# Second chunk's loads without a wait, two selections later, and fourteen identity transposes ahead of the first near step

## The chip, the cores and the metric

The kernel runs on one core of one Trainium2 chip. The metric is the device time of one execution in microseconds (us); lower is better. Engines are named as in the profile: PE (TensorE), PEld (its weight loads), DVE (VectorE), ACT (ScalarE), POOL (GpSimd), SP (SyncE, which here only issues DMAs). SPq and ACTq are the DMA-issuing instructions of SP and ACT.

## The reference

A recommendation tower. For 1024 samples 39 fields are looked up in 39 tables (rows of 16 floats, f32), giving e[b, m, d]. Two layers of a compressed interaction network follow, then three dense layers. Cut to what matters:

```
e = stack([tbl_f[ids[:, f]] for f in range(39)], axis=1)        # (1024, 39, 16)
X0 = Xi = e;  res = []
for W in (W0, W1):                                              # (39*39, 128), (39*128, 128)
    z = einsum('bmd,bnd->bdmn', X0, Xi).reshape(B, D, 39 * mi)
    Xi = einsum('bdp,po->bod', z, W);  res.append(Xi)
h = concat([sum(concat(res, 1), -1), dense_ctx], 1)             # (1024, 272)
h = relu(h @ W_top1 + b_top1);  h = relu(h @ W_top2 + b_top2);  y = h @ W_top3
```

## The kernel before

The batch is cut into 8 tiles of 128 samples, and each tile into 4 chunks of 32 samples by 16 dimensions, 512 columns. Chunks are counted c = 4t + q through the whole run. Each engine runs a program of its own; its order is written out by hand, with tables such as `NEXT_SELECT_AT` that give a (chunk, step) at which a piece of other work is slipped in.

**Getting x.** Of the 39 fields 18 are small tables. In tile 0 and tile 1 they are looked up on the core: `pick_blocks` (PE, L903) multiplies a one-hot matrix by the table and puts three fields into one PSUM bank, and `small_select` (DVE, L425 to L441, four instructions) picks the row of each out of that bank into `rows_sb`. Tile 0 has six such banks, `first_banks`. Of tile 1's six, four are picked early: PE fills `next_banks` = xg_ps, acc0, acc1, top_ps one after the other, ahead of the first chunk. DVE selects the first two before the chunks start, and the other two at steps `NEXT_SELECT_AT` = (0, 3) and (1, 2), that is in chunk 0 and chunk 1. The last two are picked by PE into `wide` at steps (1, 2) and (1, 3) and selected by DVE after step (2, 5). Everything else is gathered by POOL (L392). `turn_rows` (PE, L745) transposes `rows_sb` against the identity `ident_sb` into the four banks `wide`; ACT and DVE copy them to `s_sb`, and each copy raises `s_ready`.

**A chunk.** SP and ACT load shifted copies of x from `s_sb` back into SBUF: `a_sb` in two kinds, n = 0 and n = 1, each in three DMAs (L287), and `b_sb` in three (L292, shifts 1 to 3). For chunk 0 the work is shared: ACT issues two of the a loads of n = 0, b's shift 2 and two of the a loads of n = 1. For chunks 1 to 3 SP issues the a loads of n = 0 and all of b, and ACT those of n = 1 (for chunk 1 ACT waits for three products of chunk 0). There are two buffers of each, for even and odd chunks. DVE makes `near_sb` (L484) and then six products `z_sb` (L506), steps s = 0 to 5; `z_ready` counts them. Of `near_sb` eleven rows per step are carried into the lower part of `z_sb` by a DMA, `load_extra` (SP, L355); chunk 0 has none and uses a separate matmul group instead, `first_near` (PE, L763). PE then weighs the six steps into acc (`weigh`, L778, 4 matmuls each; an f32 matmul shows as two records). Step 0 of a chunk waits for `extra_in`, the landing of that DMA. After step 1 of chunk c PE runs `left_over` (L796, writes `wide`) and `pair_sums` of chunk c - 1 (L820), which waits for `x1g_ready`, written by ACT for chunk 0 (L648) and by DVE (`keep_x1g`, L492) after that. DVE runs `keep_x1g(c - 2)` at the beginning of chunk c.

**SP's order.** Chunk 0's loads; chunk 1's loads, which wait for the first product of chunk 0; part 1 of the weights W1 (`sum_weights`, L361, 10 fields); `load_extra(1)`; then for chunk 2 its loads, W1's part 2, and so on. The wait that the change touches:

```python
wait(sp, z_ready, 1 if c == 1 else STEPS * (c - 1))
```

`wait` does nothing for a value of 0 or less. The loads of chunk c = 1 go to the odd buffers, which nothing has used before.

**After the early part.** At steps (2, 3) and (2, 4) of tile 0 PE transposes tile 1's rows (`turn_s`), ACT copies them to `s_sb`, and SP starts tile 1's loads once all four copies are there. `repeat` (DVE) prepares those rows at step (3, 0), which DVE reaches before PE is at (2, 3).

Of the kernel before, what the change touches and what calls it, by code (L numbers as in the profile page):

```python
# [34 lines left out]
TILE = 128  # L35
# [7 lines left out]
STEPS = len(PAIRED)  # L43
# [33 lines left out]
PICK_AT = [(1, 2), (1, 3), (1, 4), (1, 5)]  # L77
HOT_AT = (0, 3)
SELECT_AT = [(2, 5)] * PARTS
NEXT_SELECT_AT = [(0, 3), (1, 2)]  # L80
REPEAT_AT = (3, 0)
TURN_AT = [[(2, 3), (2, 4)], [(2, 3), (2, 4)]]
DIAGONAL_AT = 1
# [1 line left out]
W1_AT = [(0, 1), (0, 2), (0, 3)]  # L85
W1_PARTS = [0, 8, 18, 28, FIELDS]
EARLY_GAP = 2432
FIRST_BY_ACT = 2

BLOCK = 10  # L90
# [9 lines left out]
def build(nc, ctx_t, ids, small_ids, hot_ids, tables, w0_mn, w0_nm, w1, wt1, wt1_rest, wt2, bt2, wt3,  # L100
# [6 lines left out]
    banks = small // PER_BANK  # L107
# [3 lines left out]
    with ExitStack() as ctx:  # L111
# [13 lines left out]
        ident_sb = sbuf("ident_sb", [128, 128])  # L125
# [54 lines left out]
        acc = [ctx.enter_context(nc.psum_tensor(f"acc{k}", [128, COLS], f32)) for k in range(2)]  # L180

        wide = [ctx.enter_context(nc.psum_tensor(f"wide{k}", [128, COLS], f32)) for k in range(PARTS)]
        xg_ps = ctx.enter_context(nc.psum_tensor("xg_ps", [128, COLS], f32))
        top_ps = ctx.enter_context(nc.psum_tensor("top_ps", [128, COLS], f32))

        first_banks = [*wide, xg_ps, top_ps]
        next_banks = [xg_ps, acc[0], acc[1], top_ps]
        ctx_banks = [[*acc, *wide[0:2]], [*wide[2:4], *acc]]

        first_ids_in = sem("first_ids_in")  # L190
# [56 lines left out]
        def wait(engine, semaphore, value):  # L247

            if value > 0:
                engine.wait_ge(semaphore, value)  # L250
# [47 lines left out]
        @block.sync  # L298
        def _(sp):
            by_sample = ids.rearrange("(t p) f -> p t f", p=TILE)  # L300

            def first_small_ids(t):

                sp.dma_start(small_ids_sb[:, :], small_ids[t:t + 1, :].to_broadcast([128, small * TILE])
                             ).then_inc(small_ids_in, 16)

            sp.dma_start(ids_sb[:, 0, :], by_sample[:, 0, :]).then_inc(first_ids_in, 16)
            first_small_ids(0)
            sp.dma_start(consts_sb[:, :], consts).then_inc(consts_in, 16)
            for f in range(small):  # L310
                sp.dma_start(small_table(f)[:, 0:BLOCK * DIM], tables[f].rearrange("(p h) d -> p (h d)", h=BLOCK)
                             ).then_inc(small_in[f // PER_BANK], 16)
            sp.dma_start(wt1_ctx[:, :], wt1_rest).then_inc(ctx_in, 16)
            sp.dma_start(ctx_sb[:, :], ctx_t).then_inc(ctx_in, 16)
            sp.wait_ge(far_ready, 1)
            first_small_ids(1)
            sp.dma_start(ids_sb[:, 1:, :], by_sample[:, 1:, :]).then_inc(ids_in, 16)
            sp.dma_start(ident_sb[:, :], ident).then_inc(ident_in, 16)
            for weights, dst in ((w0_mn, w0_sb), (w0_nm, w0_other)):
                sp.dma_start(dst[:, :, :], weights.rearrange("(t p) o -> p t o", p=128)).then_inc(w0_in, 16)  # L320
            sp.dma_start(bt2_sb[:, :], bt2).then_inc(bias_in, 16)

            def next_hot_ids(t):

                size = looked_up(t) * TILE
                wait(sp, far_ready, t)
                sp.dma_start(hot_ids_sb[:, 0:size], hot_ids[t - 2:t - 1, 0:size].to_broadcast([128, size])
                             ).then_inc(hot_ids_in, 16)

            def chunk(t, q):  # L330

                c = CHUNKS * t + q
                if c > 1 and q != 1:
                    load_extra(c - 1)
                if q == 0:
                    sp.wait_ge(s_ready, 4 * (t + 1))
                wait(sp, z_ready, 1 if c == 1 else STEPS * (c - 1))
                for j in range(len(TURNS)):
                    if c or j == 2:
                        load_turned(sp, t, q, 0, j)  # L340
                for shift in SHIFTS[1:]:
                    if c or shift != FIRST_BY_ACT:
                        load_shifted(sp, t, q, shift)
                if c and q == 0:
                    load_extra(c)
                for j in range(len(TURNS)):
                    if c >= CHUNKS or c == j == 0:
                        load_turned(sp, t, q, 1, j)

            def load_extra(c):  # L350

                sp.wait_ge(near_ready, c + 1)
                wait(sp, w0_done, STEPS * (c - 1))
                slots = slice(c % 2 * STEPS, (c % 2 + 1) * STEPS)
                sp.dma_start(z_sb[STACK:, slots, :],  # L355
                             near_sb[LEFT:, :]).then_inc(extra_in[c % 2], 16)

            def sum_weights(k):

                m = slice(W1_PARTS[k], W1_PARTS[k + 1])  # L360
                sp.dma_start(w1_sb[:, m, :], w1.rearrange("(m n) o -> n m o", n=OUT)[:, m, :]).then_inc(w1_in[k], 16)  # L361

            def top_weights():

                sp.dma_start(wt1_sb[:, :, :], wt1.rearrange("(c p) h -> p c h", p=128)).then_inc(top_in, 16)
                sp.dma_start(wt2_sb[:, :, :], wt2.rearrange("(c p) h -> p c h", p=128)).then_inc(top_in, 16)
                sp.dma_start(wt3_sb[:, :], wt3).then_inc(top_in, 16)

            sum_weights(0)
            for t, q in every_chunk:  # L370
                chunk(t, q)
                if (t, q) in W1_AT:
                    sum_weights(1 + W1_AT.index((t, q)))
                if (t, q) == (0, 3):
                    top_weights()
                if (t, q) == (0, 3) or t and q == 2 and t + 2 < TILES:
                    next_hot_ids(t + 2)
            load_extra(CHUNKS * TILES - 1)
            sp.wait_ge(last_y_ready, 1)
            sp.dma_start(out, y_sb[:, :, :].rearrange("p j b -> p (j b)")).then_inc(stored, 16)  # L380
            sp.wait_ge(stored, 16)
# [358 lines left out]
        def _(pe):  # L740
# [26 lines left out]
            def weigh(c, s):  # L767

                pe.wait_ge(z_ready, STEPS * c + s + 1)
                if s == 0:  # L770
                    wait(pe, extra_in[c % 2], 16 * ((c + 1) // 2))
                    wait(pe, x1g_ready, c - 1)
                    if c == 1:
                        pe.wait_ge(block_masked, banks + next_banks.index(acc[c]) + 1)
                slot = c % 2 * STEPS + s
                rows = slice(0, 128 if c else STACK)
                for g in range(GROUPS):
                    last = nc.tensor.matmul(acc[c % 2][:, g * OUT:(g + 1) * OUT],  # L778
                                            z_sb[rows, slot, g * 128:(g + 1) * 128], w0_sb[rows, s, :],
                                            start=(c > 0 and s == 0 and g == 0),  # L780
                                            stop=(s == STEPS - 1 and g == GROUPS - 1))
                last.then_inc(w0_done, 1)

            def left_over(c):

                t, q = divmod(c - 1, CHUNKS)
                pe.wait_ge(squares_ready, GROUPS * c)
                wait(pe, left_ready, PARTS * (c - 1))
                wait(pe, g_ready, PARTS * (c - 1))
                if q == 1 and t + 1 < TILES:  # L790
                    pe.wait_ge(block_masked, banks_before(t + 2))
                if q == 2 and t + 1 < TILES:
                    pe.wait_ge(s_ready, 4 * (t + 2))
                for g in range(GROUPS):
                    part = slice(g * PART, (g + 1) * PART)
                    last = nc.tensor.matmul(wide[g][:, SUMS:SUMS + OUT], squares_sb[part, c % 2, :],  # L796
                                            w0_sb[part, STEPS, :], start=True, stop=True)
                last.then_inc(left_done, 1)
# [99 lines left out]
            def pick_blocks(t, k, bank):  # L898

                hot = hot_sb if t > 1 else early_hot  # L900
                for j in range(PER_BANK):
                    f = k * PER_BANK + j
                    last = nc.tensor.matmul(bank[:, j * WIDTH:(j + 1) * WIDTH],  # L903
                                            hot[0:lines[f], f * TILE:(f + 1) * TILE], small_table(f),
                                            start=True, stop=True)
                last.then_inc(blocks_picked, 1)
# [50 lines left out]
                turn_rows(0, n)  # L957
            pe.wait_ge(hot_ready, 2)
            for k in range(PICKED_FIRST + PICKED_NEXT):
                pick_blocks(1, k, next_banks[k])  # L960
            pe.wait_ge(w0_folded, 1)
            pe.wait_ge(mask_set, 2 * GROUPS)
            first_near()
# [103 lines left out]
```

## Time and profile before

| what | value |
|---|---|
| median of 3 runs | 433.8 us (433.0 to 434.97) |
| the profiled execution, its time | 430.35 us |
| the profiled execution, its span | 428.5 us |
| mean granted TensorE clock | 0.972 |
| PE busy | 386.4 us, 90% of the span |
| DVE / ACT / POOL busy | 57% / 41% / 61% |

Span is the time from the first to the last instruction. Times inside the trace count from the start of the span, and all of the trace is one execution, which was 3.45 us quicker than the median of the runs. The page divides the span into 40 slices of 10.7 us. The granted clock is a share of 2.4 GHz: 1.00 is that, 0.50 is 1.2 GHz. An idle time in brackets names the work whose end released the instruction, as inferred from semaphores; where an instruction waited for several, the one named may be an old one.

### The profile page before, as it was taken

How to read it: one execution, taken by the hardware profiler on the slowest of the kernel's cores; microseconds unless marked ns; L12 is line 12 of the kernel's file. 1: busy time of each engine (PE TensorE's matmuls, PEld its weight loads, DVE VectorE, ACT ScalarE, POOL GpSimd, SP SyncE). 2: the span in 40 equal slices, each digit the busy share in tenths (PEclk: the TensorE clock that was granted, in tenths of full speed). 3: DMA queues.
4: the chain of work that ended last, by engine and by line, in shares of the span. 5: the costliest groups of instructions: out<-in, count | busy, mean ns of one | idle time of the engine just before them, and what ended most of it. 6: DMA issues, size and time to landing. Idle time of an engine off the chain costs nothing.

```text
span 428.5 us, 10424 instructions
## 1 busy us (share of the span) xinstructions
PE 386.4 (90%) x4150; PEld 370.4 (86%) x4150; DVE 244.4 (57%) x415; ACT 174.7 (41%) x471; POOL 260.5 (61%) x241
## 2 busy tenths in 40 slices
PE   0816959888999999999999999999999999989987
PEld 0706959787899999999999999999999999979986
DVE  0767778366936863668447763778266935724111
ACT  3051114555243535444543535363436354533311
POOL 5778778877788887877877877777777200000000
PEclk9968589999999999999999999999999999999999
DMA  5873698656526641556155724563355315430000
GB/s 167 237 181 108 169 231 242 204 153 179 135 73 177 181 132 31 180 159 182 21 151 169 191 55 131 155 192 86 88 169 159 111 34 181 156 121 15 2 0 2
DMA packets 45695, 56.90 MB, mean 133 GB/s; under 512 B 9796, under 2 KB 23471, under 8 KB 45390
## 3 DMA queue, kind: packets, MB, share of 16 engines
q1 hardware_dynamic: 37255, 52.99, 41.1%
q0 software_dynamic: 7584, 1.96, 4.4%
q10 hardware_dynamic: 806, 1.28, 1.2%
q8 instruction: 33, 0.54, 0.5%
q14 instruction: 17, 0.13, 0.1%
HBM read 13.66 MB, written 0.00 MB: 32 GB/s over the span
## 4 chain that ended last, share of the span: by engine, by line
PE 74%; SPq 6%; POOL 5%; DMA 4%; issue 4%; ACT 3%; DVE 3%; ACTq 0%; DVEq 0%
PE acc L778 33%; PE top_ps L837 14%; PE wide L820 6%; POOL rows_sb L392 5%; PE wide L745 4%; SPq L287 4%; PE top_ps L861 3%; PE wide L796 3%; PE wide L903 2%; SPq L292 2%; PE xg_ps L837 2%; PE xg_ps L807 2%; PE top_ps L851 2%; DMA a_sb<-s_sb 2%; ACT squares_sb L678 2%
## 5 line engine op out<-in xcount | busy, mean ns | idle before, releaser
L392 POOL DMA_INDIRECT rows_sb<-in_tbl,ids_sb x237 | 260.3, 1098 | 74.2 <-issue 71.9
L778 PE MATMUL acc<-w_sb,z_sb 128*128 128x128 f32 (+1 forms) x1536 | 202.7, 281 | 8.7 <-DVE z_sb L506 6.6
L778 PEld LDWEIGHTS acc<-w_sb,z_sb 128*128 128x128 f32 (+1 forms) x1536 | 187.8, 196 | 11.9 <-DVE z_sb L506 7.5
L642 ACT COPY g_sb<-wide 128x320 f32<-128x320 f32 x124 | 90.0, 733 | 159.1 <-PE wide L820 159.1
L506 DVE TENSOR_TENSOR z_sb<-b_sb,a_sb 117x512 f32<-117x512 f32 x192 | 125.4, 686 | 46.9 <-DMA b_sb<-s_sb 32.5
L837 PE MATMUL top_ps<-g_sb,w_sb 128*128 128x128 f32 x546 | 72.7, 278 | 1.6 <-ACT y_sb L668 1.6
L837 PEld LDWEIGHTS top_ps<-g_sb,w_sb 128*128 128x128 f32 x546 | 66.0, 192 | 2.9 <-ACT y_sb L668 1.8
L492 DVE TENSOR_TENSOR x1g_sb<-acc,left_sb 128x512 f32<-128x512 f32 x31 | 21.3, 688 | 55.6 <-PE acc L778 55.2
L678 ACT ACTIVATE squares_sb<-s_sb 32x128 f32<-32x128 f32 x124 | 37.9, 306 | 15.6 <-issue 13.3
L634 ACT COPY left_sb<-wide 128x128 f32<-128x128 f32 x124 | 40.8, 329 | 0.0
L820 PE MATMUL wide<-xd_sb,x1g_sb 32*128 32x80 f32 x1024 | 33.4, 267 | 1.4 <-DVE x1g_sb L492 1.4
L820 PEld LDWEIGHTS wide<-xd_sb,x1g_sb 32*128 32x128 f32 x1024 | 31.8, 188 | 1.9 <-DVE x1g_sb L492 1.7
L484 DVE TENSOR_TENSOR near_sb<-s_sb,a_sb 78x512 f32<-78x512 f32 x32 | 21.8, 682 | 19.5 <-DMA a_sb<-s_sb 19.5
L745 PE MATMUL wide<-ident_sb,rows_sb 128*120 128x128 f32 x128 | 18.2, 291 | 7.5 <-DVE rows_sb L459 7.5
L441 DVE TENSOR_REDUCE rows_sb<-block_sb 128x48 f32<-128x480 f32 x25 | 24.2, 968 | 0.9
L745 PEld LDWEIGHTS wide<-ident_sb,rows_sb 128*120 128x120 f32 x128 | 16.6, 186 | 8.3 <-issue 8.3
L629 ACT COPY s_sb<-wide 120x512 f32<-120x512 f32 x30 | 16.3, 593 | 15.6 <-PE wide L745 15.6
L515 DVE TENSOR_TENSOR xd_sb<-xg_ps,consts_sb 128x624 f32<-128x624 f32 x16 | 12.9, 805 | 14.2 <-PE wide L820 14.1
L903 PE MATMUL wide<-hot_tables,early_hot 125*128 125x161 f32 (+1 forms) x18 | 5.2, 484 | 12.6 <-DVE early_hot L415 12.6
L796 PE MATMUL wide<-w_sb,squares_sb 32*128 32x128 f32 x248 | 15.9, 327 | 0.7
L903 PEld LDWEIGHTS wide<-hot_tables,early_hot 125*128 125x128 f32 (+1 forms) x18 | 4.8, 333 | 12.6 <-DVE early_hot L415 12.6
L861 PE MATMUL top_ps<-h_sb,wt_sb 128*128 128x128 f32 x112 | 14.8, 275 | 0.0
(89 smaller groups left out, 251.6 us busy)
## 6 DMA issues: line engine op xcount, KB each, us to landing
b_sb<-s_sb SPq DMA_DIRECT2D x95, 234.0 KB
a_sb<-s_sb SPq DMA_DIRECT2D x179, 78.0 KB
z_sb<-near_sb SPq DMA_DIRECT2D x31, 132.0 KB
rows_sb<-in_tbl,ids_sb POOLq DMA_INDIRECT x237
small_ids_sb<-in_small_ids SPq DMA_DIRECT2D x2, 1152.0 KB, 7.3
hot_ids_sb<-in_hot_ids SPq DMA_DIRECT2D x5, 384.0 KB
w_sb<-in_w SPq DMA_DIRECT2D x2, 640.0 KB
wt_sb<-in_wt SPq DMA_DIRECT2D x2, 512.0 KB
```

The costliest lines, as they stand in the source:

```text
L392: nc.gpsimd.indirect_dma_start(rows_sb[:, u, f * DIM:(f + 1) * DIM], None, tables[f], bass.IndirectOffsetOnAxis(ap=ids_sb[:, t, f:f + 1], ...
L441: nc.vector.tensor_reduce(rows_sb[:, t % 2, fields.start * DIM:fields.stop * DIM].rearrange("p (f d) -> p f d", d=DIM), block_sb[:, :, :, ...
L506: nc.vector.tensor_tensor(z_sb[0:STACK, c % 2 * STEPS + s, :], b_sb[:, q % 2, shift - 1, :], a_sb[:, q % 2, n, :], ALU.mult).then_inc(z_re ...
L634: nc.scalar.copy(left_sb[:, r * OUT:(r + 1) * OUT], wide[r][:, SUMS:SUMS + OUT]).then_inc(left_ready, 1)
L642: nc.scalar.copy(kept_samples(c - 1)[:, r], summed(r)).then_inc(g_ready, 1)
L678: nc.scalar.activation(squares_sb[g * PART:(g + 1) * PART, c % 2, :], x, ACT.Square).then_inc(squares_ready, 1)
L745: last = nc.tensor.transpose(wide[n][0:HEIGHT, k * TILE:(k + 1) * TILE], rows[:, DS * n + k, :], ident_sb[:, :])
L778: last = nc.tensor.matmul(acc[c % 2][:, g * OUT:(g + 1) * OUT], z_sb[rows, slot, g * 128:(g + 1) * 128], w0_sb[rows, s, :], start=(c > 0 a ...
L796: last = nc.tensor.matmul(wide[g][:, SUMS:SUMS + OUT], squares_sb[part, c % 2, :], w0_sb[part, STEPS, :], start=True, stop=True)
L820: last = nc.tensor.matmul(wide[r][:, g * PAIR * EXT:(g + 1) * PAIR * EXT], x1g_sb[part, c % 2, g, :], xd_sb[part, c % 2, g, :, :].rearrang ...
L837: last = nc.tensor.matmul(bank[:, 0:TILE], w1_sb[:, m, :], g_sb[:, t % 2, m, :], start=(m == 0), stop=(m == FIELDS - 1))
L861: last = nc.tensor.matmul(top_ps[:, k * TILE:(k + 1) * TILE], wt2_sb[:, n, k * 128:(k + 1) * 128], h1_sb[:, n, :], start=(n == 0), stop=(n ...
```

## The change

SP no longer waits before the loads of chunk 1. The third early bank of tile 1 is wide[0] and no longer acc1, so PE waits for the four copies of s_sb ahead of that pick; the wait for the selection to be done with the bank moves from step 0 of chunk 1 to its `left_over`, which is the first to write wide[0] again. DVE makes the third and fourth early selections at (1, 2) and (2, 0) and no longer at (0, 3) and (1, 2). PE runs fourteen transposes of the identity into wide[3] after the early picks; nothing reads their result.

```diff
-NEXT_SELECT_AT = [(0, 3), (1, 2)]
+NEXT_SELECT_AT = [(1, 2), (2, 0)]
+KEPT_WARM = 14
-        next_banks = [xg_ps, acc[0], acc[1], top_ps]
+        next_banks = [xg_ps, acc[0], wide[0], top_ps]
 (SP, chunk)
-                wait(sp, z_ready, 1 if c == 1 else STEPS * (c - 1))
+                wait(sp, z_ready, STEPS * (c - 1))
 (PE, weigh, step 0)
-                    if c == 1:
-                        pe.wait_ge(block_masked, banks + next_banks.index(acc[c]) + 1)
 (PE, left_over)
                 pe.wait_ge(squares_ready, GROUPS * c)
+                if c == 1:
+                    pe.wait_ge(block_masked, banks + next_banks.index(wide[0]) + 1)
 (PE, before the chunks)
             for k in range(PICKED_FIRST + PICKED_NEXT):
+                if next_banks[k] is wide[0]:
+                    pe.wait_ge(s_ready, 4)
                 pick_blocks(1, k, next_banks[k])
+            for k in range(KEPT_WARM):
+                nc.tensor.transpose(wide[3][:, 0:TILE], ident_sb[:, :], ident_sb[:, :])
             pe.wait_ge(w0_folded, 1)
             pe.wait_ge(mask_set, 2 * GROUPS)
             first_near()
```

## Rows read from the trace of the kernel before

**Rows 1.** The page, busy time of the engines, and PE's line by slices.

```profile
PE 386.4 (90%) x4150; PEld 370.4 (86%) x4150; DVE 244.4 (57%) x415; ACT 174.7 (41%) x471; POOL 260.5 (61%) x241
...
PE   0816959888999999999999999999999999989987
```

**Rows 2.** Timeline, PE alone: start, length, line, operation, idle time before it.

```profile
31.52 3.65 PE L745 MATMUL wide<-ident_sb,rows_sb 128*120 128x128 f32 x16 [7.54 <-DVE rows_sb L459]
...
37.56 0.99 PE L903 MATMUL top_ps<-rest_tables,early_hot 125*128 125x161 f32 x6
42.14 2.05 PE L763 MATMUL acc<-w_sb,near_sb 78*128 78x128 f32 x8 [3.60 <-DVE near_sb L484]
...
46.83 7.31 PE L778 MATMUL acc<-w_sb,z_sb 117*128 117x128 f32 x40
58.55 3.26 PE L778 MATMUL acc<-w_sb,z_sb 128*128 128x128 f32 x16 [4.41 <-DVE z_sb L506]
```

**Rows 3.** Timeline, DVE alone, from the first chunk to the third.

```profile
44.02 1.89 DVE L506 TENSOR_TENSOR z_sb<-b_sb,a_sb 117x512 f32<-117x512 f32 x3 [1.53 <-DMA b_sb<-s_sb]
45.83 0.15 DVE L425 TENSOR_TENSOR row_sb<-small_ids_f,acc 128x3 f32<-128x3 f32 x1
...
47.81 1.28 DVE L506 TENSOR_TENSOR z_sb<-b_sb,a_sb 117x512 f32<-117x512 f32 x2
49.02 0.68 DVE L484 TENSOR_TENSOR near_sb<-s_sb,a_sb 78x512 f32<-78x512 f32 x1
49.62 0.68 DVE L506 TENSOR_TENSOR z_sb<-b_sb,a_sb 117x512 f32<-117x512 f32 x1
...
60.10 0.69 DVE L484 TENSOR_TENSOR near_sb<-s_sb,a_sb 78x512 f32<-78x512 f32 x1 [2.07 <-DMA a_sb<-s_sb]
...
70.19 0.67 DVE L492 TENSOR_TENSOR x1g_sb<-acc,left_sb 128x512 f32<-128x512 f32 x1
```

**Rows 4.** What SP's queue waited for from 36 to 60 us: total, times, longest.

```profile
SPq L287 <- DVE z_sb L506: 3.2, 1, 3.2
```

**Rows 5.** Timeline, SP alone: the weights' DMA and the extra rows' DMA.

```profile
47.58 0.98 SPq L361 DMA_DIRECT2D w_sb<-in_w  x1
49.72 1.38 SPq L355 DMA_DIRECT2D z_sb<-near_sb  x1
```

**Rows 6.** DMA issues from 36 to 60 us with the size of each.

```profile
b_sb<-s_sb SPq DMA_DIRECT2D x8, 234.0 KB
w_sb<-in_w SPq DMA_DIRECT2D x2, 640.0 KB
...
a_sb<-s_sb SPq DMA_DIRECT2D x8, 78.0 KB
```

**Rows 7.** By stretches: length, busy time of each engine, granted clock, DMA share, GB/s.

```profile
39.50:42.00 2.50, 0.00 (x0) 0.00 (x0) 2.25 (x4) 0.00 (x0) 1.89 (x3) 1.00 0.74 206
42.00:46.50 4.50, 4.36 (x23) 4.17 (x23) 2.90 (x7) 0.00 (x0) 3.59 (x4) 0.50 0.43 124
46.50:50.50 4.00, 4.00 (x21) 3.92 (x21) 3.76 (x6) 1.23 (x4) 3.08 (x4) 0.50 0.73 176
50.50:63.00 12.50, 8.09 (x73) 7.70 (x76) 8.00 (x14) 0.59 (x1) 9.76 (x10) 0.79 0.98 235
```

**Rows 8.** The same, cut where the granted clock changes.

```profile
42.00:52.50 10.50, 10.36 (x51) 10.09 (x52) 7.58 (x14) 1.23 (x4) 8.28 (x8) 0.51 0.65 166
...
59.00:62.50 3.50, 3.50 (x31) 3.28 (x29) 1.98 (x3) 0.00 (x0) 2.70 (x3) 0.51 1.05 237
```

**Rows 9.** The chain of work that ended last, from 72 us on.

```profile
72.19 0.85 PE wide L820 x32
...
75.02 0.87 PE wide L745 x8
...
77.75 0.60 ACT s_sb L629
78.36 0.80 SPq L287
```

## The prediction

> **What bounds the kernel now.** I read the page first. PE is busy for 386.4 us, 90% of the span, and the line by slices puts almost all of its idle time into the first quarter: slices 2 to 5 (counted from 0) hold 1, 6, 9 and 5 tenths, and from slice 6 on PE stands at 8 or 9 until the last one [rows 1]. So what the change can move lies before about 80 us, and what is won there is kept to the end only if the dense part starts earlier as a whole.
>
> Second, the timeline of PE. Three stretches of idle time surround the edit: 3.60 us before first_near, which starts at 42.14; then chunk 0, whose 40 last records take 7.31 us and end at 54.14; then 4.41 us until chunk 1 starts at 58.55 [rows 2]. The profile names a product as that last releaser. Step 0 of chunk 1 needs the seventh product, which ended at 49.62 + 0.68 = 50.30 [rows 3]. PE itself was free at 54.14. The selection on acc1, which it also waits for, was over before the products of 47.81 started. What is left of its waits is extra_in: the DMA of the eleven near rows, issued at 49.72 [rows 5]. It lies on SP's queue right behind 640 KB of W1 [rows 5, 6], in a stretch in which the DMA engines are at 0.98 [rows 7]. So chunk 1 on PE is bound by transfers that land 8.8 us after their issue, and not by DVE: a reader who takes the name in brackets at its word would credit the selections with too much.
>
> Third, the chain from there on. PE is dense from 58.55 to the pair sums at 72.19 and the transposes at 75.02; ACT copies them by 78.35, and SP starts tile 1's loads at 78.36 [rows 9]. Nothing in the change touches what follows, so the gain is about how much earlier these points come.
>
> **The change part by part.** All times below are those of the profiled execution (430.35 us, span 428.5 us); it was 0.8% quicker than the median of the runs, 433.8, and I scale the result by 433.8 / 430.35 = 1.008.
>
> *The wait.* SP waited 3.2 us for the first product [rows 4]. Without it, the six loads of chunk 1 go out from about 39.3 in place of 42.5, and the 640 KB of W1 behind them at 44.4 in place of 47.58. The extra rows' DMA still waits for near_sb of chunk 1. No load can come more than 3.2 us earlier on this account, so 3.2 is the upper bound. What it brings is the transfer time that is now idle: the share is 0.43 from 42.0 to 46.5, between stretches of chunk loads at 0.74 and 0.73 [rows 7]. Filled to 0.74 this gives 4.5 x 0.31 / 0.74 = 1.9 us, the lower bound as long as ACT's own loads don't suffer. Against the 0.98 of the full stretch the missing work would be 4.5 x 0.55 + 2.5 x 0.24 + 4.0 x 0.25 = 4.1 us, above the cap. I take 2.8, nearer to the cap, because W1 also comes 3.2 us sooner and fills the two stretches at 0.73 and 0.74. The landing of the extra rows, and PE's chunk 1 with it, moves from 58.55 to about 55.8.
>
> Is anything else late then? PE needs the extra rows issued in time. DVE: the products 2 to 4 start at 44.02, when b of shift 2 has landed from ACT's queue. I let it land 0.3 us later because of the company, so they run from 44.3. The selection of 1.98 us (45.83 to 47.81) is gone from between them and products 5 and 6 [rows 3]. near_sb of chunk 1 ends at 44.3 + (49.70 - 44.02) - 1.98 = 48.0 in place of 49.70, and the DMA is issued 1.7 us sooner, well before the queue ahead of it is through. That is why the selection's removal costs and brings nothing by itself: it is covered by the transfer.
>
> *The selections.* None is dropped. At (1, 2) there is one as before, on wide[0] now; left_over of chunk 1 waits for it, but it is done at about 52.6 and left_over comes two steps after 55.8. At (2, 0) there is a new one of 1.98 us, between products 1 and 2 of chunk 2. Before, DVE sat idle for 2.07 us ahead of near_sb of chunk 2 [rows 3] and for short waits after it, and its x1g of chunk 1 ended at 70.86, 1.3 us before the pair sums at 72.19 need it [rows 3, 9]. If the loads of chunk 2 come 2.5 us sooner, near_sb starts at 57.6, the first product at 58.2, the selection at 58.8, five products at 0.62 follow to 63.9, two selections to 67.9, and x1g ends at 68.6. PE asks for it at 72.19 - 2.7 = 69.5. Cost nothing, with about 0.9 us of cover; uncovered it would be up to 1.98 us.
>
> *The fourteen transposes.* Sixteen take 3.65 us at half clock [rows 2], 0.228 each, and eight take 0.87 us at full clock [rows 9], 0.109 each. Fourteen are 1.5 to 3.2 us. They fit into the 3.60 us between the last pick (38.54) and first_near [rows 2], so they cost nothing; 3.2 us would leave 0.4 of cover. The clock had been 1.00 up to 42.0 and is 0.5 while PE works through 42.0 to 52.5 [rows 8]. If the transposes prevent this fall, chunk 0 on PE ends right after its last product, at about 47.4 + 0.9 = 48.3, in place of 54.14. But chunk 1 can't start before 55.8. The 5.8 us won in chunk 0 turn into idle time in front of the extra rows, at no gain. And PE then has been idle for 7.5 us in place of 4.4, so its next work starts at half clock.
>
> *The clock at chunk 1.* Before, the fall came after the pause of 4.4 us, just past the restart, and 3.4 us of work ran at 0.5 [rows 8], a loss of half, 1.7 us. After an idle stretch of 7.5 us I take the one row that shows work started at half clock and ended by a rise: the transposes at 31.52, which took 3.65 us, nearly all of it cold [rows 2]. That loses 1.8 us, 0.1 more than before. Ends: no cold restart at all, 1.7 us better; and as long as from 42.0 to 52.2, 10.2 us, a loss of 5.1, 3.4 worse [rows 8].
>
> *New waits on PE.* The pick into wide[0] waits for the four copies of s_sb, there at 35.9; that pick is the third, at about 36.8. Nothing.
>
> Sum: 2.8 - 0.1 = 2.7 us. 430.35 - 2.7 = 427.65, scaled 431.0 us.
>
> **A rule weighed.** The DMA share stays under 0.75 with chunk loads alone [rows 7], with two queues, SP's and ACT's, both at work. The Trainium skill, page "DMA: Bandwidth & Descriptors", section "Queues, rings and completion order", says that SP's and ACT's queues are rings on the same 16 engines, served in turn. By that rule early loads on SP take turns from chunk 0's loads on ACT; no row here shows those two apart. This is the fourth rival below.
>
> **The rivals.** (1) *The clock stays up at chunk 1*: either the transposes are too few, chunk 0 runs cold as before and PE's pause shrinks to 55.8 - 54.1 = 1.7 us, or the pause doesn't count. Gain 2.8 + 1.7 = 4.5, scaled 429.3. For it: the clock did not fall during the first part of the 4.4 us pause before 58.55. Against it: it fell after 3.4 us of pause at 42.0. (2) *DVE or the loads of chunk 2 bind*: near_sb of chunk 2 stays at 60.10 because the DMA engines are full from 50.5 to 63 whatever was done before, and the new selection stands in its way. Then products 1 to 6 with the selection run to 60.7 + 0.6 + 2.0 + 3.1 = 66.4, two selections of 2.0 to 70.4, x1g to 71.0, pair sums at 71.1: gain 1.1, scaled 432.7, no change that can be measured. (3) *Slower, by the clock*: chunk 0 runs warm, PE pauses for 7.5 us, and then works at half clock for long. Every us of it costs a half. With 10.2 us as at 42.0 the gain is 2.8 - 3.4 = -0.6, scaled 434.4, still within the noise; it decides from 3.4 + 2 x (2.8 + 2.2) = 13.4 us of cold work. No row shows that much in one piece. (4) *Chunk 0's loads on ACT starve*: at worst they let all of chunk 1's loads go first, 3 x 234 + 3 x 78 = 936 KB [rows 6] at 206 GB/s [rows 7], 4.5 us. Then the second product starts at 48.5, near_sb of chunk 1 ends at 52.2, and with six products, the diagonals (0.7) and a selection the sixth product of chunk 1 at about 58.6. near_sb of chunk 2, six products, three selections and x1g put the end of x1g at about 69.6 to 70.3, a gain of 1.9 to 2.6: 431.2 to 431.9, and still not slower. (5) *Nothing*: 433.8.
>
> **Chances.** The forecast 0.40 (its own range 430.3 to 432.2), rival 1 0.20, rival 2 0.20, rival 3 0.10, rival 4 0.07, rival 5 0.03. The measurement tells about 0.5%, 2.2 us, from no change; that is a time below 431.6. Faster: four fifths of the forecast, all of rival 1, part of rival 4, 0.55. Same: 0.35, from the rest of the forecast, rivals 2, 4 and 5, and a little of 3. Slower: most of rival 3, 0.10, because a cold stretch that long has no row for it or against it. The range takes in rival 1 with a load that comes the full 3.2 us sooner and ends with rival 3: 428.2 to 434.4.
>
> **What would show it.** In the profile after: SP's wait of 3.2 us gone and W1's DMA issued near 44.4; DMA share above 0.7 from 42 to 46.5; clock 1.00 through chunk 0; PE's chunk 0 ending near 48 to 49 and then a pause of 7 us or so; chunk 1 starting at 55 to 56.5, at half clock; pair sums of chunk 1 near 69.5; SP's first load of tile 1 near 75.7. I am wrong if the extra rows land before 54 (then the W1 block was the cost, not the sum of all transfers), if b's shift 2 lands after 46, or if x1g of chunk 1 ends later than PE asks for it.

## The result and the profile after

The change makes the kernel 0.4% faster. Twenty executions of the changed kernel stand at a median of 429.43 us (427.06 to 432.14), twenty of the kernel before, at 431.84 us (429.72 to 436.61). The ratio is 0.9957, with a 95% interval from 0.9937 to 0.9977. The profiled execution took 429.25 us, against 430.35 before, so the two traces differ by only 1.1 us. Every ratio in this document leaves out the executions that lay more than 1.5% above the fastest of their kernel, and the medians keep them.

The page of the changed kernel, with its own span, busy times and the lines by slices:

```profile
span 427.4 us, 10453 instructions
...
PE 387.5 (91%) x4164; PEld 370.9 (87%) x4164; DVE 244.4 (57%) x415; ACT 174.7 (41%) x471; POOL 260.6 (61%) x241
...
PE   0718988879999999999999999999999999989987
...
PEclk9977698999999999999999999999999999999999
```

PE has 8, 8, 8 and 7 tenths in slices 5 to 8, where it had 5, 9, 8 and 8 [rows 1]. Something was won at 54 to 64 us, and something lost up to 96. The timeline of PE tells where:

```profile
39.03 1.69 PE L965 MATMUL wide<-ident_sb 128*128 128x128 f32 x14
42.61 1.13 PE L764 MATMUL acc<-w_sb,near_sb 78*128 78x128 f32 x8 [1.88 <-DVE near_sb L485]
...
46.35 6.68 PE L777 MATMUL acc<-w_sb,z_sb 117*128 117x128 f32 x40
55.38 2.02 PE L777 MATMUL acc<-w_sb,z_sb 128*128 128x128 f32 x16 [2.35 <-DVE z_sb L507]
...
67.76 0.50 PE L797 MATMUL wide<-w_sb,squares_sb 32*128 32x128 f32 x8 [0.36 <-DVE block_sb L436]
69.26 1.13 PE L821 MATMUL wide<-xd_sb,x1g_sb 32*128 32x80 f32 x32 [1.00 <-DVE x1g_sb L493]
70.33 3.23 PE L777 MATMUL acc<-w_sb,z_sb 128*128 128x128 f32 x16
73.35 1.54 PE L746 MATMUL wide<-ident_sb,rows_sb 128*120 128x128 f32 x8
```

Chunk 1 starts at 55.38 in place of 58.55, 3.2 us earlier [rows 2], and its first two steps take 2.02 us in place of 3.26. At the pair sums of chunk 1 two new waits have appeared, 0.36 us for a selection and 1.00 us for x1g. The two steps after them take 3.23 us where two steps at full clock take about 2 (the 16 records at 55.38), and the transposes of tile 1's rows are 1.5 us ahead of those before, which start at 74.86 in the same view; the pair sums were at 72.01 in it.

DVE alone: near_sb of chunk 1, near_sb of chunk 2, the beginning of the selection that now stands in chunk 2, and x1g of chunk 1.

```profile
47.88 0.72 DVE L485 TENSOR_TENSOR near_sb<-s_sb,a_sb 78x512 f32<-78x512 f32 x1
...
58.10 0.69 DVE L485 TENSOR_TENSOR near_sb<-s_sb,a_sb 78x512 f32<-78x512 f32 x1 [1.66 <-DMA a_sb<-s_sb]
...
59.51 0.15 DVE L426 TENSOR_TENSOR row_sb<-small_ids_f,top_ps 128x3 f32<-128x3 f32 x1
...
68.52 0.69 DVE L493 TENSOR_TENSOR x1g_sb<-acc,left_sb 128x512 f32<-128x512 f32 x1
```

near_sb of chunk 1 comes 1.1 us earlier, near_sb of chunk 2 2.0 us, and x1g, behind one selection more, 1.7 us [rows 3]. PE had won over 3 us by then, so x1g, which had been early before, is now late.

SP alone: W1's second part, the extra rows of chunk 1, and tile 1's first loads.

```profile
45.61 0.70 SPq L362 DMA_DIRECT2D w_sb<-in_w  x1
48.62 0.86 SPq L356 DMA_DIRECT2D z_sb<-near_sb  x1
...
77.36 2.40 SPq L288 DMA_DIRECT2D a_sb<-s_sb  x3
```

W1 goes out 2.0 us earlier and the extra rows 1.1 us [rows 5]. The 3.2 us of waiting are gone, but two issues of b ahead of them took 2.77 us here and 1.61 before. Tile 1's first load is issued at 77.36 in place of 78.36 [rows 9]. From there to the end of the span it is 350.0 us, and 350.1 before: the profiled gain is this one microsecond.

The stretches, with granted clock and DMA share in the last three columns (clock, share, GB/s):

```profile
42.00:46.50 4.50, 3.89 (x25) 3.62 (x25) 2.70 (x5) 0.00 (x0) 3.41 (x4) 0.68 0.71 210
...
43.60:50.50 6.90, 6.90 (x37) 6.60 (x36) 5.75 (x9) 1.23 (x4) 5.38 (x6) 0.51 0.83 223
50.50:70.90 20.40, 16.48 (x192) 15.19 (x191) 16.86 (x32) 5.03 (x14) 15.52 (x17) 1.00 0.99 226
71.00:74.40 3.40, 3.40 (x18) 3.40 (x17) 3.40 (x8) 2.53 (x8) 3.09 (x2) 0.50 1.11 336
```

The idle transfer time from 42.0 to 46.5 is filled, 0.71 in place of 0.43 [rows 7]. The clock still falls in chunk 0, from 43.6 to 50.5, transposes or not. Chunk 1 starts at full clock, after a pause of only 2.35 us, and the stretch at 1.2 GHz that chunk 1 had before [rows 8] is gone. There is one at 71.0 to 74.4 now, behind the waits for the selection and for x1g.

### The profile page after: what moved, and what is told of

The parts are those of the page before. It is cut to its first block, busy times and chain, and to the rows that moved or that the text cites. A ratio compares the mean times of both kernels' runs of the same rounds, so it can differ in the third digit from the quotient of the medians.

```text
span 427.4 us, 10453 instructions
## 1 busy us (share of the span) xinstructions
PE 387.5 (91%) x4164; PEld 370.9 (87%) x4164; DVE 244.4 (57%) x415; ACT 174.7 (41%) x471; POOL 260.6 (61%) x241
## 3 DMA queue, kind: packets, MB, share of 16 engines
q1 hardware_dynamic: 37255, 52.99, 41.2%
## 4 chain that ended last, share of the span: by engine, by line
PE 70%; SPq 6%; issue 5%; DMA 5%; POOL 5%; DVE 4%; ACT 4%; ACTq 1%; DVEq 0%
PE acc L777 30%; PE top_ps L838 15%; PE wide L821 6%; POOL rows_sb L393 5%; PE wide L746 4%; SPq L288 4%; DMA b_sb<-s_sb 3%; PE wide L797 3%; PE top_ps L862 3%; PE xg_ps L838 2%; DVE z_sb L507 2%; PE wide L904 2%; PE xg_ps L808 2%; PE top_ps L852 2%; SPq L293 2%
```

## The experiments

Each ratio is that of the kernel to the kernel before, in executions of one chip. The profile of each is one execution; how far one can be trusted is the subject of the fifth run.

**One part alone, or one part undone.** First the loads' wait alone:

```diff
 (kernel before)
-                wait(sp, z_ready, 1 if c == 1 else STEPS * (c - 1))
+                wait(sp, z_ready, STEPS * (c - 1))
```

> The kernel before with one line changed: the second chunk's loads don't wait. Theory A (the transfers carry the gain, and the later selection gives part of it back): chunk 1 starts on TensorE near 55.5 us in place of 58.55, x1g of chunk 1 is ready before TensorE asks for it, tile 1's first load goes out at 75 to 76 in place of 78.36, ratio to before 0.992 to 0.995, so at least as good as the whole change. Rival B (the selections' move carries it, by taking 2 us out of chunk 0 on VectorE): chunk 1 starts at 57 or later, ratio 0.998 to 1.001. Rival C (the transposes carry it): ratio 0.999 to 1.001.

Measured: 0.9944 (0.9905 to 0.9982). PE, with DVE's x1g of chunk 1 and SP's issue of the extra rows:

```profile
56.92 3.57 PE L778 MATMUL acc<-w_sb,z_sb 128*128 128x128 f32 x16 [3.96 <-DVE z_sb L506]
...
70.33 1.03 PE L820 MATMUL wide<-xd_sb,x1g_sb 32*128 32x80 f32 x32
```

```profile
68.00 0.68 DVE L492 TENSOR_TENSOR x1g_sb<-acc,left_sb 128x512 f32<-128x512 f32 x1
```

```profile
51.02 0.86 SPq L355 DMA_DIRECT2D z_sb<-near_sb  x1
```

One line brings as much as the whole change, as far as the intervals tell. Chunk 1 starts 1.6 us earlier than before, less than expected; the profiled execution is the longest of its twelve (434.88 us), and tile 1's first load goes out at 76.68. x1g ends at 68.68, 1.65 us before the pair sums want it, so there is no wait for it. But PE came to the pair sums only at 70.33 here. Had it been ready at 68.26, as in the changed kernel, it would have waited 0.4 us for x1g without any selection in chunk 2.

The change without the transposes:

```diff
-KEPT_WARM = 14
+KEPT_WARM = 0
```

> The changed kernel without its fourteen transposes. Theory A: the granted clock falls in chunk 0 whether they run or not, and chunk 1 waits for the extra rows anyway: chunk 1 starts at 55 to 56, ratio 0.995 to 0.997, as the whole change. Rival C: the ratio goes back to 0.998 or more, and chunk 0 ends on TensorE later than 53.03.

Measured: 0.9979 (0.9947 to 1.0012), between the theories and told apart from neither.

```profile
55.64 2.02 PE L777 MATMUL acc<-w_sb,z_sb 128*128 128x128 f32 x16 [2.81 <-DMA z_sb<-near_sb]
...
68.68 1.13 PE L821 MATMUL wide<-xd_sb,x1g_sb 32*128 32x80 f32 x32 [1.00 <-DVE x1g_sb L493]
```

Here the profile names the releaser of chunk 1 by its right name, the DMA of the extra rows; the product that it names in the trace before [rows 2] is the old one of several. The clock falls in chunk 0 here too, from 44 to 51. The wait of 1.00 us for x1g is there again, but no stretch at half clock follows it: the clock is 1.00 from 51 to 78, and tile 1's first load goes out at 75.13, 2.2 us earlier than in the changed kernel.

The change with the old wait:

```diff
-                wait(sp, z_ready, STEPS * (c - 1))
+                wait(sp, z_ready, 1 if c == 1 else STEPS * (c - 1))
```

> The changed kernel with the old wait in front of the second chunk's loads, so the selections' move and the transposes alone. Theory A: chunk 1 starts at 58 or later, near_sb of chunk 2 starts near 60, and the selection in chunk 2 makes x1g of chunk 1 late, so TensorE waits for it: ratio 0.999 to 1.004. Rivals B and C: ratio 0.995 to 0.997.

Measured: 0.9984 (0.9949 to 1.0019).

```profile
57.96 3.75 PE L777 MATMUL acc<-w_sb,z_sb 128*128 128x128 f32 x16 [5.81 <-DMA z_sb<-near_sb]
```

With chunk 1 back at 58, little or no gain is left: the ratio is just below theory A's range and 0.0014 above that of the rivals, and its interval holds both. The pause is 5.81 us and the restart is cold (3.75 us for two steps). Against the expectation PE doesn't wait for x1g, since PE is itself late.

The change with the selections where they were:

```diff
-NEXT_SELECT_AT = [(1, 2), (2, 0)]
+NEXT_SELECT_AT = [(0, 3), (1, 2)]
```

> The changed kernel with its two selections back at (0, 3) and (1, 2); loads without a wait and transposes stay. Theory A: the extra rows are late for the transfers' sake, so chunk 1 still starts at 55 to 56; VectorE has no selection in chunk 2, x1g of chunk 1 is ready 1 to 2 us sooner, TensorE doesn't wait for it, tile 1's first load goes out at 75 to 76 in place of 77.36: ratio 0.990 to 0.994. Rival B: near_sb of chunk 1 comes 2 us later and so do the extra rows: chunk 1 starts at 57 or later, ratio 0.998 or more.

Measured: 0.9951 (0.9924 to 0.9978), no better and no worse than the whole change, and between the two theories.

```profile
58.44 3.76 PE L777 MATMUL acc<-w_sb,z_sb 128*128 128x128 f32 x16 [6.77 <-DMA z_sb<-near_sb]
```

There is no wait for x1g at chunk 1's pair sums, but PE reaches them only at 72.32. For chunk 1 starts at 58.44, as rival B had it: the extra rows were issued at 50.79 and not at 48.6, and let PE go 7.65 us later. The profile is of the longest of the twelve executions (433.52 us).

**The same again, and the transposes.** The changed kernel once more, unaltered:

> The changed kernel as it is, once more, so that it stands beside the next three on one chip. Theory A: ratio 0.994 to 0.998 as in the comparison on record. What is looked for besides is the mean granted clock over the executions: 0.973 with transposes against 0.966 without them in the runs so far; if that is no accident it is above 0.970 here again.

Measured: 0.9959 (0.9917 to 1.0001). The mean clock over the twelve is 0.969, so the expected value above 0.970 did not come. The profile fell on the longest execution, span 433.2 us, and is worth reading for that:

```profile
57.94 2.02 PE L777 MATMUL acc<-w_sb,z_sb 128*128 128x128 f32 x16 [2.05 <-DVE z_sb L507]
...
71.24 2.01 PE L821 MATMUL wide<-xd_sb,x1g_sb 32*128 32x80 f32 x32 [1.00 <-DVE x1g_sb L493]
```

```profile
71.20:77.90 6.70, 6.66 (x54) 6.52 (x55) 5.71 (x10) 3.04 (x9) 5.93 (x3) 0.50 0.94 299
...
91.70:101.80 10.10, 10.10 (x79) 9.43 (x78) 8.32 (x13) 3.42 (x10) 7.67 (x9) 0.50 0.59 162
```

The same program started chunk 1 2.6 us later than in the first profile, and had three stretches at 1.2 GHz after 43 us of 10.2, 6.8 and 10.2 us, where the first had 6.9 and 3.4. So one profile can't tell a shift of 2 us at chunk 1, nor what the clock does. Taking all nine profiles with the old order of W1, chunk 1 starts at 57.0 on average where the loads don't wait (55.38, 56.92, 55.64, 58.44, 57.94 and, in the next run, 57.78) and at 58.5 where they do (58.55, 57.96, 59.06). That is 1.5 us, 0.35% of the time, and the measured gain is 0.43%. Three of the six without a wait are the longest of their twelve executions (56.92, 58.44, 57.94); the other three average 56.3, which is 2.2 us.

26 transposes in place of 14:

```diff
-KEPT_WARM = 14
+KEPT_WARM = 26
```

> The changed kernel with 26 transposes in place of 14, which last until near_sb is there. Theory E (the transposes work through the clock, a part of the time, depending on where the fall comes): the clock stays up through chunk 0, chunk 0 ends near 49 and TensorE pauses for 6 us or more before chunk 1, after which it falls; mean clock within 0.003 of that with 14, ratio within 0.002 of the change. Rival C2 (each us of transposes is a gain, since the clock in chunk 0 counts): mean clock up by 0.004 or more, ratio 0.992 or less. Rival F (they are too long and stand in front of first_near): first_near starts 0.3 us or more after near_sb, ratio 0.997 or more.

Measured: 0.9953 (0.9912 to 0.9993). PE, and two stretches by clock:

```profile
39.48 3.00 PE L965 MATMUL wide<-ident_sb 128*128 128x128 f32 x26
42.66 1.13 PE L764 MATMUL acc<-w_sb,near_sb 78*128 78x128 f32 x8 [0.18 <-issue]
...
57.78 3.76 PE L777 MATMUL acc<-w_sb,z_sb 128*128 128x128 f32 x16 [7.81 <-DMA z_sb<-near_sb]
...
73.85 1.03 PE L821 MATMUL wide<-xd_sb,x1g_sb 32*128 32x80 f32 x32
```

```profile
39.50:50.00 10.50, 10.29 (x92) 9.72 (x89) 8.74 (x16) 1.23 (x4) 8.06 (x9) 1.00 0.75 215
...
53.70:67.30 13.60, 9.52 (x70) 9.18 (x71) 10.17 (x19) 3.13 (x9) 10.55 (x11) 0.50 0.81 206
```

This is the prediction's third rival in the flesh. PE does chunk 0 at full clock, is through at 50.0, stands still for 7.81 us in front of the extra rows, and then works at half clock until 67.3. Its pair sums come at 73.85, later than before the change (72.01 in the same view). It is one execution; over twelve the kernel isn't slower than the change.

The transposes alone on the kernel before:

```diff
 (kernel before)
+            pe.wait_ge(s_ready, 4)
+            for k in range(14):
+                nc.tensor.transpose(wide[3][:, 0:TILE], ident_sb[:, :], ident_sb[:, :])
             pe.wait_ge(w0_folded, 1)
```

> The kernel before with the fourteen transposes alone (after a wait for the four copies of s_sb). Theory A: ratio 0.998 to 1.001, chunk 1 starts at 58 to 59, because it waits for the extra rows and not for chunk 0's end. Rival C: ratio 0.997 or less, mean clock 0.970 or more.

Measured: 0.9995 (0.9953 to 1.0036), mean clock 0.9675. Alone they bring nothing that can be measured. Chunk 1 starts at 59.06:

```profile
59.06 3.75 PE L778 MATMUL acc<-w_sb,z_sb 128*128 128x128 f32 x16 [4.67 <-issue]
```

**The block in front of the extra rows.** What holds chunk 1 is a small transfer (132 KB) behind 640 KB of weights in the same queue. So the order was changed:

```diff
-W1_AT = [(0, 1), (0, 2), (0, 3)]
+W1_AT = [(0, 2), (0, 3), (1, 0)]
```

> The changed kernel with each part of W1 one chunk later, so that its second part is behind the extra rows of chunk 1 in SP's queue and not ahead of them. Theory A2 (chunk 1 is late because 640 KB stand ahead of the extra rows): they land within 3 us of their issue at 48 to 49, chunk 1 starts on TensorE at 51 to 52.5 in place of 55.4; VectorE then is what TensorE waits for, at the products of chunk 1 or at x1g of chunk 1, so of the 3 us at chunk 1 one or so arrives at tile 1's first load (76 or earlier): ratio 0.990 to 0.995. Rival D (the transfers in all are the bound, in whichever order): chunk 1 starts at 54.5 or later and the ratio stays at 0.995 to 0.997.

Measured: 0.9869 (0.9814 to 0.9925), median 426.77 us, but from six executions only, five of them in the ratio, and a larger gain than either theory had. PE and SP:

```profile
47.71 8.94 PE L777 MATMUL acc<-w_sb,z_sb 117*128 117x128 f32 x56
...
66.48 1.03 PE L821 MATMUL wide<-xd_sb,x1g_sb 32*128 32x80 f32 x32
```

```profile
72.84 2.40 SPq L288 DMA_DIRECT2D a_sb<-s_sb  x3
```

There is no pause ahead of chunk 1 any more: 56 records run through, the last 40 of chunk 0 and the first two steps of chunk 1. Chunk 0 ran at half clock here (43 to 52.6, transposes or not), so chunk 1 starts only at about 54.6 (my estimate: 16 records at full clock take 2.02 us), and what it waits for is no longer the transfer but PE's own chunk 0. That start alone would also fit rival D; the next runs tell them apart. Pair sums come at 66.5, tile 1's first load at 72.84, 5.5 us earlier than before. Only 3.1 us of it are in its span (425.4).

The same without the transposes:

```diff
-KEPT_WARM = 14
+KEPT_WARM = 0
```

> The kernel with W1 later, the loads' wait gone and the selections moved, without the transposes. Where the extra rows are early, TensorE's own work in chunk 0 is on the path, so the clock in chunk 0 counts. Theory H (the transposes pay where nothing else holds chunk 1): ratio 0.989 to 0.993, 0.002 to 0.006 above the same with transposes, mean clock lower by 0.003 or more. Rival (they never pay): the same ratio within 0.002, 0.986 to 0.988, and the same mean clock.

Measured: 0.9912 (0.9869 to 0.9955). PE, and two of its stretches:

```profile
45.49 4.73 PE L777 MATMUL acc<-w_sb,z_sb 117*128 117x128 f32 x40 [0.36 <-DVE z_sb L507]
52.54 2.02 PE L777 MATMUL acc<-w_sb,z_sb 128*128 128x128 f32 x16 [2.32 <-DMA z_sb<-near_sb]
```

```profile
39.50:50.00 10.50, 7.53 (x67) 7.08 (x65) 8.19 (x14) 1.23 (x4) 8.24 (x8) 1.00 0.69 202
...
89.00:95.70 6.70, 6.70 (x55) 6.55 (x56) 4.31 (x7) 4.07 (x12) 5.17 (x6) 0.50 0.64 174
```

The extra rows let PE go 4.0 us after their issue at 48.55, where in the changed kernel it was 6.8. In the four profiles with W1 later and a pause it is 4.0 to 4.5 us, in the nine with W1 ahead 5.9 to 9.8. And here the clock stays at 1.00 through chunk 0 without any transposes, while in the changed kernel it fell with them. The ratio is 0.004 above the one with transposes, in the direction of theory H, and so is the mean clock, 0.968 against 0.974, but the intervals overlap: open. The Trainium skill, page "DMA: Bandwidth & Descriptors", section "Queues, rings and completion order", says that on each DMA engine a queue's descriptors are consumed in ring order; 4.0 us against 6.8 agree with it.

W1's order alone on the kernel before, the same edit of `W1_AT`:

> The kernel before with each part of W1 one chunk later and nothing else: the old wait, the old selections, no transposes. Theory A2 (the W1 block ahead of the extra rows was the cost at chunk 1, and the loads' wait a smaller one): the extra rows of chunk 1 land by 53 to 54, chunk 1 starts on TensorE without a pause when chunk 0 ends, near 54, pair sums of chunk 1 at 67 to 68, ratio 0.989 to 0.993, better than the change on record. Rival G (the order of W1 pays only once the loads go out early): chunk 1 starts at 56 or later, ratio 0.996 or more.

Measured: 0.9954 (0.9916 to 0.9992), about half of the gain that was expected.

```profile
53.84 3.18 PE L778 MATMUL acc<-w_sb,z_sb 128*128 128x128 f32 x16 [3.30 <-DVE z_sb L506]
```

Chunk 1 starts at 53.84, as theory A2 had it, 4.7 us earlier than before, with the old wait in place. So W1's block costs chunk 1 more than the wait does. Of the time expected from that half came. In this profile tile 1's first load goes out at 73.64, also 4.7 us earlier, but from there to the end of the span (430.2) it is 356.6 us in place of 350.1, with the clock at half from 95 to 98.6 and from 112.5 to 119.

W1 later with the selections early:

```diff
-NEXT_SELECT_AT = [(1, 2), (2, 0)]
+NEXT_SELECT_AT = [(0, 3), (1, 2)]
```

> The kernel with W1 later, loads without a wait and transposes, and its two selections back at (0, 3) and (1, 2). Theory A2: now near_sb of chunk 1 sets when the extra rows are issued and nothing covers the selection in chunk 0: chunk 0's last products and the extra rows come 2 us later; TensorE, busy with chunk 0 at half clock until 53 or so, hides most of it, and x1g of chunk 1 is no later. Ratio 0.986 to 0.991. If the place of the selections matters by itself it is 0.990 or more.

Measured: 0.9979 (0.9942 to 1.0016), worse than expected.

```profile
54.46 2.02 PE L777 MATMUL acc<-w_sb,z_sb 128*128 128x128 f32 x16 [3.11 <-DMA z_sb<-near_sb]
...
65.76 1.13 PE L777 MATMUL acc<-w_sb,z_sb 128*128 128x128 f32 x8 [2.32 <-issue]
```

Chunk 1 starts 1.9 us later than with the selections late and no transposes. The extra rows are issued at 50.47 in place of 48.55 and let PE go 4.0 us later in both, so once W1 is out of the way the place of the selections counts at chunk 1. In the time it is not shown: this interval overlaps that of 0.9912. There is also a pause of 2.32 us ahead of step 0 of chunk 2. The version with the selections late and no transposes has one of 1.53 us there:

```profile
63.06 1.13 PE L777 MATMUL acc<-w_sb,z_sb 128*128 128x128 f32 x8 [1.53 <-issue]
```

A part of W1 stands in front of the extra rows of chunk 2, but so it did in the kernel before, where PE came there later. The extra rows of chunk 2 are issued at 57.41 here and at 55.49 to 56.03 with the selections late. In this profile the clock falls right after the pause, for 10.2 us, and the first load of tile 1 goes out at 79.89.

W1 and the top layers' weights later:

```diff
-                if (t, q) == (0, 3):
+                if (t, q) == (1, 1):
                     top_weights()
```

> As the kernel with W1 later, and the top layers' weights behind chunk 1 of tile 1 in SP's order in place of chunk 3 of tile 0. The extra rows of chunk 3 then don't stand behind 1 MB: the pause of 3.1 us ahead of chunk 3 at 76 us shrinks to 1 us or less. Theory: SP's first load of tile 1 and the issue of the loads after it set the pace there, so the ratio is within 0.002 of 0.987. Rival: the pause is on the path, ratio 0.983 or less.

Measured: 0.9977 (0.9941 to 1.0014), eight executions in the ratio.

```profile
52.99 3.65 PE L777 MATMUL acc<-w_sb,z_sb 128*128 128x128 f32 x16 [2.83 <-DMA z_sb<-near_sb]
...
66.88 1.13 PE L821 MATMUL wide<-xd_sb,x1g_sb 32*128 32x80 f32 x32 [0.23 <-DVE x1g_sb L493]
```

The part that it shares with the run of 0.9869 went just as well, pair sums at 66.88 and tile 1's first load at 73.33. The pause ahead of chunk 3, 3.06 us in that run, is gone, as expected. Yet its time is not below that of the change, and neither the theory nor the rival of this run had that. The four kernels with W1 later and loads without a wait stand at 0.987, 0.991, 0.998 and 0.998.

## Why the prediction was right, and where it was not

The forecast was 431.0 us against 433.8, a ratio of 0.9935 and a gain of 2.8 us. Measured is 0.9957, a gain of 1.9 us (2.4 by the medians), on the right side and inside the range. The bound set for telling a change from none was 0.5%; by it the result is at the edge of no change, though its interval lies below 1. The mechanism at the start was right; two terms behind it were not, and that the sum came out near the measured ratio is partly luck, as the paragraph on the clock at chunk 1 shows.

*What holds chunk 1.* Right. The extra rows behind W1: in seven profiles the trace names that DMA as the releaser, and with W1 out of its way chunk 1 starts at 52.5 to 54.6. The forecast left open whether the cost was the W1 block or the sum of all transfers, and its sign for the block, rows landing before 54, did not show in the changed kernel; 4.0 to 4.5 us after the issue against 5.9 to 9.8 show the block.

*The loads, 2.8 us.* 3.2 us in the first profile, 1.5 on the average of nine. The line alone brings a gain clear of the noise (0.9944). With the wait kept nothing clear is left (0.9984, 0.9995); without it the ratios are 0.9944 to 0.9979. So the loads bring the gain; the intervals leave room for a small share of the other two parts. 2.8 was too much by about one on the average, and the lower bound of 1.9, worked out from the idle share between two stretches of loads, was the better guess. One reason is to be seen: W1 was forecast at 44.4, 3.2 us sooner, and went out at 45.61, 2.0 sooner. b's shift 2 came 0.7 us later (44.76 for 44.02), not 0.3.

*The selection taken out of chunk 0, nothing.* Not contradicted in the time: 0.9951 with it in chunk 0, 0.9957 without. But the issue of the extra rows moves with it (51.0 and 50.8 against 48.0 to 49.0), and their landing seems to, by about 1 us on average (57.7 against 56.7), which the spread of 2.6 us between two profiles of one kernel covers. Behind a shorter queue the start follows the issue, 54.46 for an issue at 50.47, 52.54 and 52.99 for 48.55 and 48.49.

*The selection put into chunk 2, covered by 0.9 us.* Wrong, and this is the step that failed. I had PE at the pair sums at 69.5 and x1g ending at 68.6. PE was ready at 68.26, because its clock had stayed up, and x1g ended at 69.21. PE waited 0.36 and 1.00 us, and the wait of 1.00 came back in two more profiles; x1g later than PE asks was one of the signs of being wrong. Most of the miss, 1.2 us, is PE's early arrival, and 0.6 is x1g's lateness. The selection's own share is smaller than its 1.98 us: from near_sb of chunk 2 to the end of x1g DVE took 11.1 and 11.2 us with it (changed kernel, no transposes) and 10.8, 10.4 and 10.7 without (before, loads alone, selections early), since without it DVE stands idle for loads of b and for PE's picks, 1.5 us in the kernel before. No run has PE early, W1 in its old place and no selection in chunk 2, so how much of the 1.4 us the selection costs stays open; 0.4 to 0.8 is my estimate from these stretches.

*The transposes keep the clock up in chunk 0.* The forecast counted on it. Wrong for this execution (43.6 to 50.5 at half clock) and right for the four profiles of 26 transposes, selections early, and W1 later in two forms. Without any, the clock fell in three profiles and stayed up in two. What follows from it was right in both forms: it gained nothing by itself (0.9995 alone), and where chunk 0 is fast, PE stands still longer and starts cold (7.81 us, then half clock to 67.3). Chunk 0 at full clock ended at 50.0 in that run, not at 48.3.

*The clock at chunk 1, 0.1 us.* It was rival 1's case, +1.7: a short pause and no cold restart. But the waits of the failed step were followed by a stretch at half clock at 71.0, 3.4 us long, which took the 1.7 back. Whether the waits cause that fall is not shown: without the transposes the same wait of 1.00 us had none behind it. Counted by the timeline, PE is 3.2 us ahead at chunk 1, 2.8 at the pair sums, 1.5 at tile 1's transposes, and SP 1.0 at tile 1's loads (77.36, forecast 75.7). A larger shift of chunk 1 than forecast and a warm restart were set off by the waits and a later cold stretch, and none of the last three is in the sum.

*Slips in the working.* 427.65 x 1.008 is 431.1. The lower end of the range, by its own terms (3.2 + 1.7), is 428.9 and not 428.2. The pair sums before are at 72.01 in the timeline, where the other times come from, so the cover was 0.2 us smaller from the start.

## What to carry to other kernels

When an engine waits for several things, strike out those that are over and look at what is left, above all at small DMAs behind large ones in a queue; the name that the profile gives can be an old one. Work moved out of the way of one wait must be put where the engine behind it still has slack after the gain, not only before it. A filler that keeps TensorE's clock up is worth something only if TensorE's own work is what the next step waits for; if it only lengthens the pause behind it, the clock can fall there, as it did behind 5.81, 6.77 and 7.81 us here.

## What the runs showed of the hardware

The granted clock differs from execution to execution of one program, and the time with it. Over 99 executions of the kernel before, those with a mean clock under 0.962 took 435.1 us on average (26 of them), those from 0.970 to 0.974 took 430.8 us (21): about 1% in time. Without the executions that the ratios leave out it is 433.4 (11) against 430.8 (21), 0.6%, still more than the change itself. The changed kernel had 6.9 and 3.4 us at 1.2 GHz behind 43 us in one profile and 10.2, 6.8 and 10.2 in another. The Trainium skill, page "TensorE: Matmul & The Clock Gate", section "Part 1: The HAM clock gate (the "warmup" mystery)", says that the number of cold matmuls at the start of one and the same kernel is run-variable. These two profiles show the same of stretches in the middle.

Part of what is won early is given back this way. From tile 1's first load to the end of the span it was 350.1 us before and 350.0 in the changed kernel, but 352.6 with W1 later, 353.4 with W1 later and no transposes, and 353.2 with the top weights later; there the clock was at half for 3.4 us from 76.6, for 6.7 us from 89.0 (shown above) and for 10 us from 83.6, and in two of them near the end. PE's busy time in that part was 337.5 and 337.6 us before and in the changed kernel, 340.5, 342.3 and 341.5 in these three, and its idle time no longer, so the loss is slower work and not waiting. Whether a kernel that comes to tile 1 earlier must meet such stretches, or whether these three did by chance, the runs don't tell. So the version with W1 later, the lowest here with 426.77 us and 0.9869, is the best candidate and not a settled one: six executions, and near relatives at 0.9912 to 0.9979.
